# The operands of the gate broadcast and of the experts' bias products get 128 rows, with zeros in rows 32 to 127

### What is the reference?

```python
logits = xt @ gate_w.T
scores = softmax(logits)
top_vals, idx = top_k(scores, 2)
weights = take_along_axis(scores, idx, axis=1)
xs = xt[:, None, :] * weights[:, :, None]
for e in range(8):
    mask = (idx == e)
    h  = silu(einsum('tkd,hd->tkh', xs, w1[e]) + b1[e])
    x2 = einsum('tkh,dh->tkd', h, w2[e]) + b2[e]
    x3 = einsum('tkd,hd->tkh', xs, w3[e]) + b3[e]
    y  = y + sum(x2 * x3 * mask[:, :, None], axis=1)
z = silu(xt @ sw1.T) * (xt @ sw2.T) @ sw3.T
```

### What does the change do?

`sel`, `b3s` and `gT` get 128 partitions instead of 32, and the products of `wide` and `up` read all of them. GpSimd writes zeros over the three at its start; the copies that fill the first 32 rows wait for it.

```diff
-        sel = sb("sel", [GATE_ROWS, E, P], F32R)
-        b3s = sb("b3s", [GATE_ROWS, E, P], F32R)
+        sel = sb("sel", [P, E, P], F32R)
+        b3s = sb("b3s", [P, E, P], F32R)
...
-        gT = sb("gT", [GATE_ROWS, B, T], F32R)
+        gT = sb("gT", [P, B, T], F32R)
...
+        gate_pad = sem("gate_pad")
...
                 elif what == "gate_t":
-                    act.copy(gT[:, b, :], bank[0:GATE_ROWS, 0:T]).then_inc(act_done, 1)
+                    if b == 0:
+                        act.wait_ge(gate_pad, 1)
+                    act.copy(gT[0:GATE_ROWS, b, :], bank[0:GATE_ROWS, 0:T]).then_inc(act_done, 1)
...
             def make_gate_rows():
                 dve.wait_ge(gate_rows_in, 32)
-                dve.tensor_copy(sel[:].rearrange("p e n -> p (e n)"), sel_f).then_inc(consts_made, 1)
+                dve.wait_ge(gate_pad, 1)
+                dve.tensor_copy(sel[0:GATE_ROWS].rearrange("p e n -> p (e n)"), sel_f).then_inc(consts_made, 1)
                 link(dve.tensor_copy(b3_hi, b3_f))
-                dve.scalar_tensor_tensor(out=b3s[:].rearrange("p e n -> p (e n)"), in0=b3_hi.bitcast(F32),
+                dve.scalar_tensor_tensor(out=b3s[0:GATE_ROWS].rearrange("p e n -> p (e n)"), in0=b3_hi.bitcast(F32),
                                          scalar=C("alpha")[0:GATE_ROWS, :], in1=b3_f, op0=ALU.mult, op1=ALU.add
                                          ).then_inc(consts_made, 1)
...
             link(pool.memset(half[:], -0.5))
-            link(pool.memset(half8[:], -0.5))
+            link(pool.memset(sel[:].bitcast(F32), 0.0))
+            link(pool.memset(b3s[:].bitcast(F32), 0.0))
+            link(pool.memset(gT[:].bitcast(F32), 0.0))
+            pool.memset(half8[:], -0.5).then_inc(gate_pad, 1)
...
                 elif what == "u":
                     pool.wait_ge(ssq_done, B * TT)
+                    pool.wait_ge(gate_pad, 1)
```

### Where does the old version spend its time?

The page is one execution under the profiler, slowest core; times in us unless marked ns, Lnnn a source line. Parts: engine busy times, 40 slices in busy tenths (PEclk is TensorE's granted clock), DMA queues, the critical chain, the costliest instruction groups (busy, mean ns, idle before and its releaser), DMA issues.

```text
span 242.8 us, 3827 instructions
## 1 busy us (share of the span) xinstructions
PE 211.0 (87%) x1154; PEld 152.9 (63%) x1154; DVE 151.1 (62%) x464; ACT 104.6 (43%) x283; POOL 54.0 (22%) x95
## 2 busy tenths in 40 slices
PE   0786479699878679979999979999999999999995
PEld 0564366567556455757665756767786768686764
DVE  4469855547492794776558458858984764474432
ACT  2000038155204186435374546775915732483330
POOL 1360200441041000220200351114112351323332
PEclk9995555955797999996599999999999999999999
DMA  6826288011122121000011001100000000000001
GB/s 198 293 82 195 79 230 327 1 65 54 33 44 72 65 45 25 3 1 0 1 37 33 0 0 37 34 0 3 22 0 0 4 1 22 0 3 0 0 0 43
DMA packets 17139, 12.45 MB, mean 51 GB/s; under 512 B 9024, under 2 KB 16416, under 8 KB 16992
## 3 DMA queue, kind: packets, MB, share of 16 engines
q1 hardware_dynamic: 14912, 6.90, 9.9%
q10 hardware_dynamic: 2208, 5.32, 6.7%
HBM read 8.44 MB, written 0.52 MB: 37 GB/s over the span
## 4 chain that ended last, share of the span: by engine, by line
PE 52%; DVE 1%; issue 1%; ACT 0%; ACTq 0%; DVEq 0%
PE dve_bank L655 7%; PE act_bank L647 7%; PE act_bank L648 6%; PE act_bank L650 4%; PE act_bank L594 3%; PE dve_bank L584 3%; PE act_bank L576 3%; PE dve_bank L640 2%; PE dve_bank L615 2%; PE dve_bank L669 2%; PE act_bank L660 2%; PE act_bank L449 2%; PE act_bank L561 1%; PE act_bank L512 1%; PE dve_bank L660 1%; PE dve_bank L612 1%
## 5 line engine op out<-in xcount | busy, mean ns | idle before, releaser
L769 ACT ACTIVATE hx<-act_bank,we 128x256 f32<-128x256 f32 x32 | 15.2, 475 | 36.1 <-PE act_bank L650 36.1
L1065 POOL TENSOR_TENSOR ctok<-ctok,cT 128x256 f32<-128x256 f32 x28 | 20.4, 729 | 44.6 <-DVE cT L994 43.5
L913 DVE TENSOR_REDUCE mx<-dve_bank 128x2 f32<-128x512 f32 x32 | 20.7, 686 | 10.4 <-PE dve_bank L496 10.3
L725 ACT ACTIVATE pT<-act_bank 128x512 f32<-128x512 f32 x32 | 17.6, 596 | 15.1 <-PE act_bank L512 14.9
L994 DVE SCALAR_TENSOR_TENSOR cT<-dve_bank,we,hx 128x256 f32<-128x256 f32 x32 | 15.0, 482 | 10.8 <-PE dve_bank L655 10.8
L1021 POOL TENSOR_SCALAR veps<-mv 128x2 f32<-128x2 f32 x16 | 3.1, 191 | 83.9 <-DVE mv L849 83.7
L647 PE MATMUL act_bank<-xw,we 128*128 128x256 f32 x64 | 20.3, 399 | 0.0
L655 PE MATMUL dve_bank<-hx,we 128*128 128x256 f32 x64 | 19.5, 404 | 0.2 <-ACT hx L770 0.2
L987 DVE TENSOR_TENSOR xw<-xnT,dve_bank 128x512 f32<-128x512 f32 x16 | 10.9, 684 | 13.3 <-PE dve_bank L640 13.3
L648 PE MATMUL act_bank<-xw,we 128*128 128x256 f32 x64 | 19.0, 379 | 0.0
L496 PE MATMUL dve_bank<-kstack,qstack 49*128 49x256 f32 x64 | 14.9, 368 | 4.5 <-DMA qstack<-parts 4.5
(11 more groups left out here) (165 smaller groups left out, 448.2 us busy)
## 6 DMA issues: line engine op xcount, KB each, us to landing
we<-pack_e ACTq DMA_DIRECT2D x1, 1932.0 KB, 11.2
kstack<-parts SPq DMA_DIRECT2D x24, 64.0 KB, 2.6
qstack<-parts SPq DMA_DIRECT2D x24, 64.0 KB, 2.6
w2h<-head_weights SPq DMA_DIRECT2D x16, 96.0 KB, 2.4
cT<-ctx_features SPq DMA_DIRECT2D x4, 256.0 KB, 4.2
ctok<-ctx_tokens ACTq DMA_DIRECT2D x1, 1024.0 KB, 6.8
wb<-pack_b ACTq DMA_DIRECT2D x1, 594.5 KB, 6.4
xs<-x_tokens SPq DMA_DIRECT2D x4, 128.0 KB, 3.3
```

Of the source, the lines that this page charges most:

```text
L725: act.activation(pT1[:, i].rearrange("p c t -> p (c t)"), bank[:], ACT.Exp, scale=HD1 ** -0.5).then_inc(act_done, 1)
L769: act.activation(hx[:, k % EXPERT_BUFS, 0, :], bank[:, 0:T], ACT.Silu, bias=X("b1")[:, i:i + 1])
L913: dve.tensor_reduce(mx[:, b, :, i], bank[:].rearrange("p (t s) -> p t s", t=TT), AX.X, ALU.max).then_inc(dve_done, 1)
L1065: ins = pool.tensor_tensor(yT[:, b % 2, :], yT[:, b % 2, :], prod[:, k % EXPERT_BUFS, :], ALU.add)
```

### How long did it take before?

| what | value |
|---|---|
| time, median of 3 runs | 243.4 us (243.15 to 245.55) |
| the profiled execution, its span | 242.8 us |
| TensorE busy, matmuls | 211.0 us (87%), 1154 of them |
| VectorE busy | 151.1 us (62%) |
| ScalarE busy | 104.6 us (43%) |
| GpSimd busy | 54.0 us (22%) |

### Faster or slower?

The kernel now needs 6.3% less time.

The changed kernel takes 229.4 us (median of 4 runs, 228.58 to 232.47), the kernel before 243.6 us (median of 4): the ratio is 0.937, with a 95% interval of 0.929 to 0.944. The profiled execution took 228.58 us, its span is 226.8 us.

A forecast was written before the change was run, and what follows sets the result against it. TensorE was taken to bound the kernel from about 130 us on. 243.4 - 15.6 (borders) + 5 (waits) + 0.5 (memsets) = 233.3 us; the forecast was set a little below, 232.5 us, range 227.5 to 238.5.

The forecast's parts named there:

- gain at the borders: TensorE's stretch from about 130 us: about 78 row-count changes between neighbouring products vanish at 0.2 us each, saving 15.6 us.
- time given back as waits: Same TensorE stretch: a third of the saving, 5 us, returns as waits, with VectorE busy 33.5 of about 39 us.
- memsets: GpSimd's start: three large memsets ahead of work first coming at 5.43 us cost 0 to 2 us, likely 0.5.
- The cause: TensorE's products: each change of row count between neighbours costs 0.2 us; added zero rows cost nothing per column.
- the number format: Rival: TensorE's gap belongs to fp32r, nothing saved, memsets delay first normalisation by 2 us: 245.4 us; chance of slower 0.03.

### Why was the prediction right, and which term was off?

The prediction was 232.5 us, range 227.5 to 238.5; measured were 229.4 us against 243.6. Its sum was 243.4 - 15.6 + 5 + 0.5 = 233.3 us (gain at the borders, time given back as waits, memsets), and the forecast was put 0.8 us below it without a reason. With the terms as measured it would be 243.4 - 14.0 + 0.3 = 229.7 us. The time given back was 4.7 us too large and the gain 1.6 us too large; that these two partly cancel, and that the 0.8 us pointed the right way, is luck.

- **The cause** was right: the gain is TensorE's cost of changing between operands of at most 32, at most 64 and more rows. The chain before had the 32-row bias product at 0.31 us and the 128-row passes behind it at 0.63; after they cost 0.12 and 0.43. With all products back at 32 rows and everything else of the change left in, the stretch behind the first broadcast was 112.2 us, as before the change (112.3), against 98.6 with 128 rows. The count of borders (places where the row class changes between neighbours) fits the parts too: with only the bias products at 128 rows 53 of 79 borders go, and the stretch was 9.5 us shorter than before; with only the gate broadcasts at 128 rows 16 go, and it was 2.6 us shorter. The Trainium skill has a rule that fits this, "TensorEngine Tiling (Array Packing)", section Key Properties: "Changing tiling mode (not just tile) drains the TensorE". Its section Available Configurations has the classes 128, 64 and 32 rows. By these 96 rows would belong with 128 and 64 rows would not, and the traces agree: 98.6 us with 96 rows, 112.1 us with 64. No row of a trace names a mode, so that these products change it is inferred from the times.
- **What the 0.2 us consists of is not separated.** Before, the weight load of a bias product (0.18 us) began at 151.91 us, just as the record of the product ahead of it ended (151.98), and the load engine had stood idle for 0.33 us; after, such a load began at 147.45 us, well inside the product ahead (until 147.83). So a load that is no longer hidden may be most of the price, but no run tells it from other costs of the border.
- **Not the number format.** The prediction took bf16 products that cost nothing beside fp32 ones as a sign that the format isn't what costs. The change kept the format of the bias product and the cost went, which settles it; and a pair of 32-row gate broadcasts moved from 0.23 to 0.43 us when only the rows of the bias product ahead of it were changed.
- **The gross gain, 78 borders at 0.2 us, 15.6 us, was a little too large.** The prediction had counted 78. A count over the order of the steps, with products tiled over columns as a class of their own, gives 165 borders before and 86 after, so 79 go. TensorE's busy time behind the first broadcast fell from 107.6 to 93.6 us, 14.0 us or 0.18 per border. The entry into a bias product gave 0.19 us (0.31 to 0.12), the exit to a 128-row fp32 product 0.20 (0.63 to 0.43); a pair of transposes behind it gave 0.15 (0.37 to 0.22).
- **The step that failed is the give-back: "I give back a third, 5 us".** TensorE's idle time in that stretch rose from 4.6 to 4.9 us, so 0.3 us came back. I had argued from VectorE's share of busy time, 33.5 of about 39 us. The waits of TensorE behind the first broadcast, before and then after (engine, tile and line that waited <- what it waited for: us in total, times, longest us), show what a share can't:

```profile
PE act_bank L449 <- DVE xn L857: 1.4, 1, 1.4
PE dve_bank L640 <- issue: 0.5, 1, 0.5
PE dve_bank L655 <- ACT hx L770: 0.2, 1, 0.2
```

```profile
PE act_bank L450 <- DVE xn L861: 1.4, 1, 1.4
PE dve_bank L641 <- issue: 0.5, 1, 0.5
PE dve_bank L656 <- ACT hx L773: 0.4, 1, 0.4
```

  They are the same three waits, longer by 0.2 us in all. Other engines' results were ready with time to spare (the work is interleaved over four batches, which is the likely reason, though no run takes it away), and taking 12% off the stretch doesn't use it up. It is used up in places: with 64 rows four saved borders among the scores of one batch turned into waits for VectorE and ScalarE and brought nothing.
- **The memsets at the start, put at 0 to 2 us, likely 0.5, cost nothing that can be seen there.** The three that write the zeros took 0.95 to 0.98 us each and ended at 3.9 us, and GpSimd's first normalisation began at 5.54 us where it had begun at 5.43. TensorE's first depooling product, 40 us later, began at 47.52 us, where it was 47.58 before. By the ratio the kernel with the memsets but 32-row products was 0.4 to 1.4% slower than the kernel before, though its median over all runs was lower (243.2 us against 245.0). Its profile, whose stretch behind the first broadcast is 0.1 us shorter than before, doesn't explain this; it stays open.

In short: the change made the kernel 6.3% faster because TensorE, which sets the pace from 128 us on, no longer changes its row class 79 times, at 0.18 us each, and because almost none of it was lost to waits.

### What carries over to other kernels?

Where TensorE is busy without a break, look in the chain for products that cost more than their passes, and at the row counts on either side: a small-row product between 128-row ones costs itself and its follower about 0.2 us each here, more than the product (0.12 us). Zero rows up to the neighbours' class take that away (96 were enough, 64 no use), and all small products that touch each other should be moved together. How much comes back as waits is read from the waits of the bound engine, not from the busy share of the others.

### What did the runs show of the hardware?

A 96-row weight load and product cost as much as one of 128 rows (0.12 us in the chain, 190 ns the load), a 64-row one as much as one of 32 rows (0.31 us beside 128-row products). The cost lies at the border: 0.23 us for two 32-row products behind a 32-row one, 0.43 behind a 128-row one. A border between 64 and 32 rows costs as well: behind the 64-row scores two 32-row products took 0.42 us in the kernel before, and two 64-row ones 0.23.

At the start GpSimd's memsets slowed VectorE. Timeline of the changed kernel, start us, us, and then the same VectorE instruction before:

```profile
1.89 0.95 POOL L1019 MEMSET b3s<- 128x1024 f32 x1
...
2.38 0.60 DVE L793 CAST const_rows<-qkf 1x256 fp32r<-1x256 f32 x1
2.90 0.98 POOL L1020 MEMSET gT<- 128x1024 f32 x1
3.02 1.00 DVE L794 TENSOR_SCALAR const_rows<-qkf 1x256 fp32r<-1x256 f32 x1
```

```profile
2.69 0.28 DVE L791 TENSOR_SCALAR const_rows<-qkf 1x256 fp32r<-1x256 f32 x1
```

One row of 256 numbers took 1.00 us instead of 0.28, until just behind the end of the memset that had begun ahead of it (3.88 us). This delayed the constant rows' transfers by 1 us (the first was issued at 4.04 us, before at 3.00), but TensorE's first product began at 5.92 us, where it was 5.98 before. The Trainium skill, "SBUF — State Buffer", section Who interferes with whom, says that VectorE in a mode that uses both pairs of ports contends with GpSimd: whichever of the two issues first gets the shared pair for its whole instruction, and the other blocks. The trace agrees in its times, though it doesn't name the mode: the cast at 2.38 us, 0.28 us long before, ran on to 2.98, 0.14 us behind the end of the memset that it had met (2.84), and the instruction in the rows ended 0.14 us behind the end of the next.
